# Down scales loaded as two rows per quadrant and spread by a stream shuffle, in a gated cross-attention and feed-forward layer

## What was changed

The down scales get the layout of the other two: `down_scales` holds two rows per quadrant, is loaded in two transfers into two partitions of every 32, and a third "spread" step stands on VectorE just before the scale step of chunk 14. The order of the loads and both lists of counts are new.

```diff
-WIDE = (False, False, True)
+WIDE = (False, False, False)
...
-ACT_COUNTS = (2, 0, 0, 2, 0, 4, 1, 0, 0, 0, 3, 0, 0, 4, 1, 4, 0, 0, 5, 0, 0, 0, 6, 1, 2, 1, 0, 4, 2, 0, 0, 4, 1,
-    0, 1, 2, 2, 3, 0, 10, 0, 4, 4, 0, 5, 0, 5, 1)
-DVE_COUNTS = (0, 0, 0, 1, 2, 0, 5, 1, 4, 1, 4, 5, 6, 1, 8, 3, 1, 4, 1, 0, 6, 0, 1, 0, 0, 8, 3, 8, 1, 4)
+ACT_COUNTS = (0, 3, 0, 1, 0, 4, 0, 0, 1, 3, 0, 1, 0, 3, 2, 0, 3, 0, 5, 0, 0, 0, 2, 5, 0, 3, 0, 3, 2, 2, 0, 3, 1,
+    0, 1, 2, 1, 5, 0, 5, 1, 3, 4, 5, 1, 2, 0, 5)
+DVE_COUNTS = (0, 0, 1, 0, 3, 0, 2, 3, 3, 5, 4, 2, 7, 0, 4, 5, 5, 1, 2, 1, 0, 1, 0, 3, 2, 0, 8, 9, 3, 5)
...
-LOADS = "xpcppppppcppcpsppcpcpsppppcppcpppcppcppppcppcpppcpppcpcppcscccccc"
+LOADS = "xpcppppsppcpppcppcppcppppcppspcppcpcpppppcppcpppcpppscppcpccccccc"
```

## The computation

```python
x = x + tanh(g_xattn) * attention(layernorm(x), ctx, Wq, Wk, Wv, Wd)   # 32 heads, 8 k/v groups, causal
x = x + tanh(g_ffn) * ffn(layernorm(x))
def dequant(q, absmax):                     # one scale for 64 codes of 4 bits (held as int32)
    return (NF4_CODE[q].reshape(-1, 64) * absmax[:, None])
def ffn(x):                                 # Wg, Wu: 1792 x 512, Wd: 512 x 1792, all dequantised
    return (silu(x @ Wg.T) * (x @ Wu.T)) @ Wd.T
```

## Where the time went without the edit

| | |
|---|---|
| time, median of 3 (lowest to highest) | 144.59 us (144.35 to 144.89) |
| time of the profiled execution | 145.02 us |
| spans of its eight cores | 141.5 to 143.0 us |
| span shown by the page | 142.1 us |
| TensorE busy | 136.4 us, 96% |
| ScalarE busy | 115.0 us, 81% |
| VectorE busy | 112.4 us, 79% |
| DMA | 34.05 MB, mean 240 GB/s |
| chain that ended last | TensorE 89%, DMA 7% |

### Its profile

How to read it: one execution, slowest core, us unless ns; L and a number is a source line. 1 busy time by engine, 2 the same in 40 slices (tenths; PEclk the granted TensorE clock), 3 DMA queues, 4 the chain that set the end, 5 groups by cost and what they waited for, 6 DMA issues and landing times.

```text
span 142.1 us, 2100 instructions; the slowest of 8 cores (141.5 to 143.0 us)
## 1 busy us (share of the span) xinstructions
PE 136.4 (96%) x698; PEld 93.6 (66%) x698; DVE 112.4 (79%) x191; ACT 115.0 (81%) x192; POOL 6.2 (4%) x13
## 2 busy tenths in 40 slices
PE   5997999999999999999999999999999999999991
PEld 5996996779579949654948755447544454664440
DVE  0420027999958979999999889979999999999972
ACT  4024189979999896999999999998799999998600
POOL 8500000000000000000000000000400000000000
PEclk9999999999999999999999999999999999999999
DMA  5999999999999999999999999999971000000002
GB/s 154 244 281 329 311 331 359 314 311 345 313 332 319 332 333 309 299 357 339 315 337 329 334 346 308 329 355 325 312 266 42 0 0 0 0 0 0 0 0 74
DMA packets 9401, 34.05 MB, mean 240 GB/s; under 512 B 1056, under 2 KB 1312, under 8 KB 9256
## 3 DMA queue, kind: packets, MB, share of 16 engines
q1 hardware_dynamic: 9392, 33.94, 73.9%
HBM read 33.67 MB, written 0.26 MB: 239 GB/s over the span
## 4 chain that ended last, share of the span: by engine, by line
PE 89%; DMA 7%; SPq 1%; DVE 0%; issue 0%; DVEq 0%
PE bank L579 24%; PE bank L636 17%; PE bank L612 17%; PE bank L698 8%; DMA piece<-weights 7%; PE bank L589 5%; PE bank L566 5%; PE bank L604 5%; PE bank L597 2%; PE bank L625 2%; PE bank L644 1%; PE bank L650 1%; PE bank L547 1%; DVE tokens L539 0%; SPq L230 0%
## 5 line engine op out<-in xcount | busy, mean ns | idle before, releaser
L422 DVE SCALAR_TENSOR_TENSOR line<-line,held 128x1024 f32<-128x1024 f32 x21 | 25.7, 1222 | 6.3 <-ACT held L304 6.1
L579 PE MATMUL bank<-xn_t,piece 128*128 128x128 f32 x256 | 30.1, 275 | 0.0
L579 PEld LDWEIGHTS bank<-xn_t,piece 128*128 128x128 f32 x256 | 29.4, 192 | 0.6 <-issue 0.5
L304 ACT ACTIVATE bent<-ff_w 128x1024 f32<-128x1024 int32 x21 | 22.0, 1049 | 7.4 <-DMA ff_w<-ff_q 7.4
L612 PE MATMUL bank<-piece,o_t 128*128 128x512 f32 x56 | 26.3, 592 | 0.0
L439 DVE SCALAR_TENSOR_TENSOR ff_w<-line,absmax 128x1024 f32<-128x1024 f32 x21 | 25.6, 1220 | 0.1
L426 DVE SCALAR_TENSOR_TENSOR line<-line,bent 128x1024 f32<-128x1024 f32 x21 | 25.6, 1219 | 0.0
L636 PE MATMUL bank<-ff_w,xn_t 128*128 128x512 f32 (+1 forms) x64 | 24.6, 540 | 0.0
L304 ACT ACTIVATE held<-held 128x1024 f32<-128x1024 f32 x21 | 22.1, 1052 | 1.0 <-DVE held L418 1.0
L304 ACT ACTIVATE line<-ff_w 128x1024 f32<-128x1024 int32 x21 | 22.0, 1049 | 0.0
L304 ACT ACTIVATE bent<-bent 128x1024 f32<-128x1024 f32 x21 | 22.0, 1048 | 0.0
(11 more groups left out here) (59 smaller groups left out, 120.9 us busy)
## 6 DMA issues: line engine op xcount, KB each, us to landing
piece<-weights SPq DMA_DIRECT2D x40, 512.0 KB, 13.3
ff_w<-ff_q SPq DMA_DIRECT2D x21, 512.0 KB, 14.3
absmax<-down_scales SPq DMA_DIRECT2D x1, 1024.0 KB, 18.4
tokens<-x_ctx SPq DMA_DIRECT2D x1, 513.0 KB, 4.0
out<-tokens SPq DMA_DIRECT2D x1, 192.0 KB, 1.9
absmax<-up_scales SPq DMA_DIRECT2D x2, 40.0 KB
out<-tokens SPq DMA_DIRECT2D x1, 64.0 KB, 1.7
absmax<-gate_scales SPq DMA_DIRECT2D x2, 16.0 KB
```

Source lines behind the costliest of these rows:

```text
L304: nc.scalar.activation(dst[:, :], src, ACT.Prelu, bias=offset, scale=slope, alpha=alpha).then_inc(done, 1)
L422: nc.vector.scalar_tensor_tensor(total, total, CEILING, held[c % 2][:, :], ALU.min, ALU.add).then_inc(summed, 1)
L579: mm = nc.tensor.matmul(bank[:, e * P:(e + 1) * P], w[:, e, k * P:(k + 1) * P], tokens[:, k, :], start=(k == 0), stop=(k == KT - 1))
```

## A guess before measuring

The prediction took TensorE to bound the kernel almost everywhere, with VectorE nearly full from 100 to 138 us. 144.6 plus 1.9 for the shuffle on the path, less 0.2 for an earlier TensorE, gave 146.3 us, range 144.6 to 147.2.

## Timing with the edit

Change in run time: +1.9%.

The kernel became slower: 147.46 us (147.15 to 147.56, 4 runs) against 144.69 us (4 runs, one more than stand behind the 144.59 above), a ratio of 1.0188 with a 95% interval of 1.0159 to 1.0217. The profiled execution took 147.15 us, with core spans of 143.7 to 144.8 us. The forecast was 146.3 us with a range up to 147.2.

The account below looks back on a forecast made before the run.

Parts of the forecast that it names:

- Slower, through the shuffle and not through the loads: Third shuffle on VectorE, just before the scaling of chunk 14, adds 2.56 us; chance of slower 0.74.
- 0.3 of idle time that may be absorbed: VectorE, busy 37.45 of 38 us from 100 to 138 us, may hide 0.3 us of the added shuffle.
- About 0.3 of slack: At the end, last chunk scaled by 137.77, TensorE's last eight multiplies starting at 138.0: about 0.3 us of room.
- An earlier TensorE may give 0.2 back: New load order can win back at most 1.1 us of TensorE's DMA waits; 0.2 us was taken off.
- Fewer bytes there free nothing: The dropped 1 MB load, issued at 82.5 us, comes after TensorE's last DMA waits, so removing it gains nothing.
- The sum: 2.56 us less 0.3 slack and 0.3 idle leaves about 1.9 on the path; less 0.2 gives 146.3 us.
- The other side: Through the attention VectorE and ScalarE run ahead, using VectorE's 2.8 us idle from 80 to 100 us: 143.8 us; faster 0.12.

## Review

### Why the prediction was right in direction and too low

**The main cause** is the third stream shuffle. It took 2.50 us on VectorE in the closing stretch (from the epsilon step of the second layer norm to the last scaling of weights), where VectorE has almost no pause, and TensorE can end only after that scaling. That stretch grew from 34.71 to 37.35 us, by 2.64 us on the median core. The effect of the shuffle's length alone is shown twice. In the old order and counts with the narrow layout, cutting the shuffle from 2.48 to 0.19 us made the stretch 2.28 us shorter (37.85 to 35.57) and the time 148.77 to 146.01 us. In the new kernel a second shuffle of 2.47 us made the stretch 2.57 us longer and the time 150.32 us.

**A second cause shows only without the long shuffle**: the new closing counts (how many steps each `fill()` runs from the end of the attention on). With the shuffle in the new kernel cut to 32 columns and nothing else, the stretch fell by 1.51 us only, to 35.84, and the time to 145.60 us, since VectorE then waits 0.29 and 0.57 us for ScalarE. With the closing counts of the old kernel as well (one step added for the small shuffle), the stretch was 34.94 us and the ratio to the old kernel 1.0021 instead of 1.0188: 2.41 us of stretch and 2.4 us of time for both together. The long shuffle was not run with these old closing counts, so how the 2.64 us divide between the shuffle and the counts is open within that.

- **Slower, through the shuffle and not through the loads: right.** The forecast had its length at 2.56 us, by a line through the two shuffles that were there; it measured 2.50. The Trainium skill, "VectorE: DVE Perf Modes", section "The perf-mode tier table", has a stream shuffle in the slowest mode only, at about 2,400 ns for 2,048 elements in bf16, and names the same mode for fp32. The trace agrees, with 2.50 us in float32. The section "Rules for kernel authors" of the same page of the Trainium skill says that all permutations cost the same; with the shuffle doubled, the spreading one took 2.52 and the identity 2.47 us.
- **"0.3 of idle time that may be absorbed": wrong, nothing was.** The half microsecond that VectorE lacks from full between 100 and 138 us was taken for room. Part of it lies around the statistics steps ahead of the stretch, the rest in small gaps between steps. Within the closing stretch VectorE was idle for 0.34 us before (34.37 busy of 34.71) and for 0.36 us after (36.96 of 37.32, core 6). The stretch grew by the whole shuffle and 0.14 us more.
- **"About 0.3 of slack" at the end: wrong, there was none.** It was read off by taking the last eight multiplies back from the last residual, and comparing their start with the end of the last scaling. But in the new kernel, where TensorE waits for that scaling (1.6 us in two waits for the last two chunks), the eight still start 0.15 us after its listed end (139.74 against 138.37 + 1.22), so a gap of that kind is no room. The better reading is the tail, from the start of the last scaling to the start of the last residual. With slack in the old kernel, a later scaling would have made the tail shorter by it. The tail is 3.23 to 3.25 us on all eight cores of the old kernel and of the new one. The old kernel had its two engines in a tie: TensorE showed no wait, and yet VectorE's last step already set the end.
- **"An earlier TensorE may give 0.2 back": not seen.** In the profiled executions the epsilon step came 0.92 us earlier on the median core (100.55 against 101.47). Most of that is the execution: the old kernel's median core span is 142.7 us in it, against 142.1 in eleven others, and over the kernels with the narrow layout the median core's epsilon step came at 100.55 to 101.18 us in the new order and at 100.85 and 101.04 in the old. With the new order, the small shuffle and old closing counts the kernel was no faster than before (1.0021, 1.0000 to 1.0041).
- **The sum.** The forecast put 1.9 us on the path and took 0.2 off. These three allowances, 0.3 of slack, 0.3 of idle time and 0.2 given back, are the step that failed: each measured nothing. Without them it is 2.56, or 147.2 us. Measured are 2.4 us in the slowest core's span (median 145.1 against 142.7) and 2.77 us in the time. The last 0.3 to 0.4 lie outside the spans or in the spread between runs, and stay open.
- **"Fewer bytes there free nothing": right for the old order, and half of the story for the new.** The old layout loads 1 MB more. In the old order this was one of the last loads, and without it, with the shuffle of 32 columns, the kernel was no faster (1.0082). The new order has the scales earlier, ahead of code chunks. With the 1 MB put back in that place the kernel took 149.13 us: ScalarE waited 2.6 us for a chunk, TensorE 2.2 us for ScalarE, and TensorE's granted clock fell to 0.50 on two of eight cores. The other part of that time is in the closing counts, one step off there without the third shuffle: the closing stretch was 36.16 us, with VectorE waiting 1.4 us for ScalarE. So the new order wants the lighter load, which does not make it pay.
- **The new counts.** The forecast had no term for them. They fit the long shuffle: in the old order and counts the narrow layout took 148.77 us, 1.3 us more than the whole change, with a closing stretch 0.5 us longer (37.85 against 37.35) and a lower granted clock on two cores in three of four executions. Without the long shuffle they cost: 35.84 us of closing stretch, against 34.94 with the old ones, since ScalarE waits 0.72 us for TensorE ahead of work that VectorE needs.
- **The other side**, VectorE running ahead through the attention: it did get to the attention's first residual 2.6 us earlier (the median core at 95.25 instead of 97.86 us), but with two chunk steps still to do before the next one, which before were done ahead of both. By the last residual both kernels had done 54 steps, and the lead was gone.

What was not tried is the long shuffle with the old closing counts and one step added, the shuffle in a place where VectorE idles, from 80 to 100 us, or on another engine. The kernels with 32 columns also compute with wrong scales; whether other values change the time by themselves was not tested.

### What to carry to other kernels

When two engines reach the end together, the one that shows no wait can hide that the other is the limit: compare the time from the helper's last step to the end over several versions before granting it slack. An added step went to the end at its full length here, where that engine was 98.6% busy (37.45 of 38 us). Bytes taken off a queue are worth something only where a wait ends on a transfer; here they were paid for with 2.5 us of the scarcest engine. Where a list of steps is cut by counts, one step inserted shifts all later shares: here a step of 0.19 us cost 0.86 us of the closing stretch until one count was raised by one, and 0.23 us then.

### What was not expected of the hardware

- In the narrow layout with old counts, TensorE of core 1 waited 1.65 us, until 124.43 us, and then worked without a pause to 140 us; core 0 did about the same. Their granted clock was still 0.98 and 0.99 from 125 to 130 us, and then 0.81 to the end; core 3 with the same idle time stayed at 1.00. The level is neither 2.4 nor 1.2 GHz. The Trainium skill, "TensorE: Matmul & The Clock Gate", section "Seeing it yourself", names a peak-current limiter at 13/16 (0.81) which takes the whole die. The level agrees; the reach does not, for in this execution cores 2 and 3 of the same die had means of 0.997 and 1.000. In another execution of the same kernel cores 2 and 3 had 0.978 each, and cores 0 and 1 1.000 and 0.999. What set it off is not known from these runs.
- After the 2.2 us of waiting in the kernel with the 1 MB put back, core 7 went down to 0.50, that is 1.2 GHz, and was back at 1.00 from 99 us. Core 4 fell too, after 1.92 us of idle time from 90 to 95 us, but core 6, idle for 2.03 us there, stayed at 1.00. In the kernel after, core 6, waits of 0.68, 1.06 and 0.51 us from 130 us on left the clock at 1.00.
- The closing stretch repeats to within 0.1 us over the eight cores of every profiled execution, while the spans of the cores differ by 0.7 to 2.6 us. A stretch between two steps of one engine resolved 0.2 us in one execution, which the times did only over ten.
